# A pairwise-interaction tower on one core: two more units transposed, one instruction for a unit's products, and part of the late sums on GpSimd

### What does this kernel compute?

```python
II, JJ = np.triu_indices(32, k=1)
e = jnp.stack([tbl_f[ids[:, f]] for f in range(32)], axis=1)   # 1024 x 32 x 64
z = jnp.sum(e, axis=-1)
outer = jnp.einsum('bpd,pde,bpe->bp', e[:, II, :], kernels, e[:, JJ, :])
h = jnp.concatenate([z, outer, dense_ctx], axis=1)             # 1024 x 544
h = jnp.maximum(h @ W_top1 + b_top1, 0.0)                      # 512
h = jnp.maximum(h @ W_top2 + b_top2, 0.0)                      # 256
y = h @ W_top3                                                 # 1
```

### Which lines change?

Two of the summed squares, (2, 8) and (5, 12), are computed transposed: 14 units are across and 17 summed, which makes seven fold groups instead of six. The other small units are cut anew so that the products of every unit are one DVE instruction of 1024 columns, through a broadcast or strided view of x, where seven units had two. Each tile has its own schedule: tile 0, tiles 1 to 3, 4 to 6, and 7. ACT takes 160 pairs in tile 0 (152 before), 174 in tiles 1 to 3 (163 before), 159 in tiles 4 to 6 and 157 in tile 7; where it takes all 16 pairs of a unit, DVE has no sum for it. In six units of tiles 4 to 6 and seven of tile 7, GpSimd adds the upper 32 columns of each of DVE's pairs to the lower 32, between its gathers, and DVE reduces 32 columns instead of 64, three units later. ACT empties PSUM at places given in parts of a unit, so also between two of its pair sums. The third layer of a tile is computed and emptied along with the second layer of the next. The product slots become 6 and 8.

```diff
-R_SLOTS = 5
-T_SLOTS = 6
+R_SLOTS = 6
+T_SLOTS = 8
...
+def corner(b):
+    return upright((b, b + 2, 2), (b + 1, b + 2, 2))
+def neighbours(b):
+    return upright(*((c, c + 1, 1) for c in range(b, b + 8, 2)))
...
-SUMMED_SQUARES = [(11, 12), (10, 12), (7, 8), (6, 8), (5, 8), (4, 8), (3, 4), (2, 4), (1, 4), (0, 4), (2, 8), (5, 12)]
+SUMMED_SQUARES = [(11, 12), (10, 12), (7, 8), (6, 8), (5, 8), (4, 8), (3, 4), (2, 4), (1, 4), (0, 4)]
...
-UNITS = [upright((12, 13, 3), (14, 15, 1)), square(11, 12), square(10, 12),
-         upright((13, 14, 2), (9, 10, 2)), square(9, 12), upright((8, 9, 3), (10, 11, 1)), square(8, 12),
+UNITS = [corner(12), square(11, 12), square(10, 12),
+         corner(8), square(9, 12), neighbours(8), square(8, 12),
          square(7, 12), square(7, 8), square(6, 12), square(6, 8),
-         square(5, 12), square(5, 8), square(4, 12), square(4, 8), upright((4, 5, 3), (6, 7, 1)),
+         square(5, 12), square(5, 8), square(4, 12), square(4, 8), corner(4),
          square(3, 12), square(3, 4), square(3, 8), square(2, 12), square(2, 4), square(2, 8),
-         square(1, 12), square(1, 4), square(1, 8), upright((5, 6, 2), (1, 2, 2)), square(0, 12),
-         upright((0, 1, 3), (2, 3, 1)), square(0, 8), square(0, 4), WITHIN]
+         square(1, 12), square(1, 4), square(1, 8), corner(0), square(0, 12),
+         neighbours(0), square(0, 8), square(0, 4), WITHIN]
...
-KINDS = "SSSTSSTTTSSTSSTTSTSTSSSTTSSTSSS"
-WITHIN_AT = 10
+FIRST = {'kinds': None, 'within': 16, 'act': [3, 9, 16, 7, 6, 13, 16, 12, 0, 12, 16, 12, 14, 16, 1, 0, 7], 'pool': (), 'folds': ((16, 2), (20, 1), (26, 1), (30, 3)), 'z': 2, 'at': {}, 'ahead': {'x': 4.5, 'h': 0, 'l1': 3.0, 'l2': 6.25, 'l3': 2.0, 'fold': 4.0, 'x0': 2.25, 'x1': 4.75}}
+EARLY = {'kinds': 'STSTSSTTSTTSSSTSTTSSSTTTTSTSSSS', 'within': 10, 'act': [12, 12, 13, 16, 7, 3, 14, 11, 8, 10, 12, 10, 14, 9, 0, 14, 9], 'pool': (), 'folds': ((6, 1), (11, 1), (20, 1), (30, 4)), 'z': 2, 'at': {'h': 7, 'l1a': 13, 'l1b': 16, 'l2': 24}, 'ahead': {'x': 3.5, 'h': 3.75, 'l1': 0.25, 'l2': 1.5, 'l3': 4.25, 'fold': 0.5, 'x0': 3.25, 'x1': 1.25}}
+LATER = {'kinds': 'STTSTTTSSSSSTTSSSSSTTTSSTTSTSTS', 'within': 1, 'act': [16, 16, 16, 16, 0, 1, 4, 7, 6, 11, 14, 11, 16, 7, 0, 3, 15], 'pool': (4, 5, 8, 9, 13, 14), 'folds': ((7, 1), (10, 1), (24, 1), (30, 4)), 'z': 3, 'at': {'h': 10, 'l1a': 13, 'l1b': 17, 'l2': 21}, 'ahead': {'x': 2.0, 'h': 6.5, 'l1': 2.25, 'l2': 1.75, 'l3': 2.0, 'fold': 5.5, 'x0': 6.5, 'x1': 1.75}}
+FINAL = {'kinds': 'TSTSSTTTSSSSSTTSSSSTSTTSTTSTSTS', 'within': 2, 'act': [12, 16, 13, 3, 4, 8, 10, 16, 2, 0, 16, 16, 16, 16, 5, 1, 3], 'pool': (3, 4, 5, 6, 8, 9, 14), 'folds': ((7, 1), (10, 1), (26, 1), (30, 4)), 'z': 0, 'at': {'h': 10, 'l1a': 13, 'l1b': 17, 'l2': 21}, 'ahead': {'x': 6.25, 'h': 5.75, 'l1': 4.25, 'l2': 0, 'l3': 3.0, 'fold': 5.0, 'x0': 6.75, 'x1': 1.25}}
+SCHEDULES = [FIRST] + [EARLY] * 3 + [LATER] * 3 + [FINAL]
+X_AT = {1: (0, 1, 6, 13), 2: (-11, -6, 6, 13), 3: (-6, 0)}
+POOL_LAG = 3
+POOL_GATHERS = 8
...
-        return ([(0, s, 2 * (s + 8), 2 * (s + 8) + 1, False) for s in range(8)]
-                + [(1, s, 2 * s, 2 * s + 1, True) for s in range(8)])
+        return ([(0, s, 2 * s, 2 * s + 1, False) for s in range(8)]
+                + [(1, s, 2 * (s + 8), 2 * (s + 8) + 1, True) for s in range(8)])
...
-FIRST_ACT_PAIRS = [5, 8, 5, 14, 4, 7, 4, 13, 9, 6, 14, 10, 8, 12, 4, 6, 9, 10, 4]
-ACT_PAIRS = [9, 13, 10, 7, 10, 11, 5, 11, 8, 8, 13, 4, 4, 11, 10, 9, 7, 6, 7]
-EVACUATED_AHEAD = {'x': 4, 'h': 4, 'l1': 4, 'l2': 4, 'l3': 2, 'fold': 1}
-FIRST_FOLDS = ((12, 2), (22, 2), (30, 2))
-FOLDS = ((12, 2), (21, 2), (30, 2))
-Z_WITH = 2
-MLP_AT = {'h': 4, 'l1a': 8, 'l1b': 15, 'l2': 23, 'l3': 25}
-X_AT = {1: (-6, 1, 3, 12), 2: (-8, -1, 2, 12), 3: (-7, 2)}
 def act_pairs(t, r):
-    return FIRST_ACT_PAIRS[r] if t == 0 else ACT_PAIRS[r]
+    return SCHEDULES[t]["act"][r]
+def act_sums():
+    return [(t, r) for t in range(TILES) for r in range(SPT) if act_pairs(t, r) > 0]
+def dve_sums_after(t):
+    after = {p: [] for p in range(UPT)}
+    for r, u in enumerate(sums_in_order(t)):
+        if act_pairs(t, r) < UNIT_PAIRS:
+            lag = POOL_LAG if r in SCHEDULES[t]["pool"] else 1
+            after[min(ORDERS[t].index(u) + lag, UPT - 1)].append(r)
+    return after
+DVE_SUMS_AFTER = [dve_sums_after(t) for t in range(TILES)]
+DVE_SUMS = [(t, r) for t in range(TILES) for p in range(UPT) for r in DVE_SUMS_AFTER[t][p]]
+ACT_SUMS = act_sums()
+POOL_SUMS = [(t, r) for t in range(TILES) for r in SCHEDULES[t]["pool"]]
...
-    for n, (p, count) in enumerate(FOLDS if t else FIRST_FOLDS):
-        if n == (Z_WITH if t else 2):
-            parts[p].append(("z", t))
-        parts[p] += [("fold", t, g + k) for k in range(count)]
+    for n, (p, count) in enumerate(folds):
+        these = [("fold", t, g + k) for k in range(count)]
+        if n == SCHEDULES[t]["z"]:
+            these.insert(1 if n == 0 else 0, ("z", t))
+        parts[p] += these
         g += count
     assert g == GROUPS
     if t:
-        parts[MLP_AT["l1a"]].append(("l1", t - 1, 0))
-        parts[MLP_AT["l1b"]].append(("l1", t - 1, 1))
-        parts[MLP_AT["l2"]].append(("l2", t - 1))
-        parts[MLP_AT["l3"]].append(("l3", t - 1))
+        parts[at["l1a"]].append(("l1", t - 1, 0))
+        parts[at["l1b"]].append(("l1", t - 1, 1))
+        parts[at["l2"]].append(("l2", t - 1))
+    if t == LAST:
+        parts[folds[-1][0]].append(("l3", t - 1))
...
+def emptied():
+    lists = {}
     for t in range(TILES):
+        ahead = SCHEDULES[t]["ahead"]
         for p in range(UPT):
             for part in PARTS[t][p]:
                 if part in BANK_USES or part[0] in ("x", "h") or part == ("fold", t, GROUPS - 1):
-                    at = t * UPT + p - EVACUATED_AHEAD[part[0]]
-                    lists[max(at, 0) // UPT][at % UPT if at >= 0 else -1].append(part)
-    return lists
-EVACUATED = evacuated()
+                    name = f"x{part[2]}" if part[0] == "x" and part[1] > 2 else part[0]
+                    at = max(t * UPT + p - ahead.get(name, ahead[part[0]]), 0)
+                    tile, place = divmod(int(at), UPT)
+                    pairs, k = 0, 0
+                    if ORDERS[tile][place] in SUMMED:
+                        pairs = act_pairs(tile, sums_in_order(tile).index(ORDERS[tile][place]))
+                        k = math.ceil((at - int(at)) * pairs)
+                    if k == pairs and at > int(at):
+                        tile, place = divmod(int(at) + 1, UPT)
+                        k = 0
+                    lists.setdefault((tile, place, k), []).append((at, part))
...
+            def begin(t, r):
+                p = ORDERS[t].index(sums_in_order(t)[r])
+                pool.wait_ge(prod_done, t * UPT + p + 1)
+                mine = UNIT_PAIRS - act_pairs(t, r)
+                pairs = prod[:, (t * SPT + r) % R_SLOTS, 0:mine * DIM].rearrange("b (p e) -> b p e", e=DIM)
+                nc.gpsimd.tensor_tensor(pairs[:, :, 0:DIM // 2], pairs[:, :, 0:DIM // 2], pairs[:, :, DIM // 2:DIM],
+                                        ALU.add).then_inc(begun, 1)
+            def gathers_ahead(t, r):
+                return min((t + 1) * FEATURES + POOL_GATHERS + ORDERS[t].index(sums_in_order(t)[r]), TILES * FEATURES)
             pool.wait_ge(ids_in, 16)
             for t in range(TILES):
                 before = t - X_SLOTS
                 if before >= 0:
                     pool.wait_ge(prod_done, (before + 1) * UPT)
                 for n in range(FEATURES):
+                    for unit in POOL_SUMS:
+                        if gathers_ahead(*unit) == t * FEATURES + n:
+                            begin(*unit)
                     f = FEATURES - 1 - n
                     nc.gpsimd.indirect_dma_start(
                         x[:, t % X_SLOTS, f * DIM:(f + 1) * DIM], None, tables[f],
                         bass.IndirectOffsetOnAxis(ap=ids_sb[:, t, f:f + 1], axis=0)).then_inc(
                             gathered[t % X_SLOTS][n // (2 * GATHER_DUOS)], 16)
+            for unit in POOL_SUMS:
...
+                if gathers_ahead(*unit) == TILES * FEATURES:
+                    begin(*unit)
...
+                    if t:
+                        layer3()
...
-            def sum_unit(t, p):
-                u = ORDERS[t][p]
-                r = sums_in_order(t).index(u)
-                mine = UNIT_PAIRS - act_pairs(t, r)
-                dve.wait_ge(prod_done, t * UPT + p + 1)
-                nc.vector.tensor_reduce(
-                    h_in[:, t % 2, SUM_AT[u]:SUM_AT[u] + mine],
-                    prod[:, (t * SPT + r) % R_SLOTS, 0:mine * DIM].rearrange("b (p e) -> b p e", e=DIM),
-                    X_AXIS, ALU.add).then_inc(dve_summed, 1)
+            def sum_unit(t, r):
+                p, wide = ORDERS[t].index(sums_in_order(t)[r]), DIM
+                if r in SCHEDULES[t]["pool"]:
+                    dve.wait_ge(begun, POOL_SUMS.index((t, r)) + 1)
```

(135 more changed lines are left out.)

### Where does the old version spend its time?

How to read it: one execution, slowest core, us unless ns; L and a number is a source line. 1 busy time by engine, 2 the same in 40 slices (tenths; PEclk the granted TensorE clock), 3 DMA queues, 4 the chain that set the end, 5 groups by cost and what they waited for, 6 DMA issues and landing times.

```text
span 421.7 us, 12357 instructions
## 1 busy us (share of the span) xinstructions
PE 375.5 (89%) x4237; PEld 267.2 (63%) x4237; DVE 373.9 (89%) x463; ACT 344.9 (82%) x2669; POOL 242.4 (57%) x262
## 2 busy tenths in 40 slices
PE   0267889799979999899997999899997999899997
PEld 0135556568748777477766677477765687477756
DVE  0149998999999989999999999999999999999993
ACT  0137886799888997998799987998799987998894
POOL 5777777777777777777777777777774000000000
PEclk9998999999998999999999999999999999999999
DMA  3878311111111111111111111111111000000000
GB/s 102 284 292 299 106 30 25 31 27 30 28 28 29 26 30 26 31 28 28 28 28 29 28 30 27 30 28 29 27 28 23 2 2 2 2 3 2 2 2 0
DMA packets 12049, 19.35 MB, mean 46 GB/s; under 512 B 6730, under 2 KB 6738, under 8 KB 11219
## 3 DMA queue, kind: packets, MB, share of 16 engines
q0 software_dynamic: 8192, 8.40, 10.1%
q1 hardware_dynamic: 3794, 10.17, 6.8%
HBM read 18.55 MB, written 0.00 MB: 44 GB/s over the span
## 4 chain that ended last, share of the span: by engine, by line
PE 61%; DVE 21%; issue 10%; ACT 3%; POOL 2%; DMA 2%; DVEq 0%
PE y L461 21%; PE y L449 16%; DVE prod L657 11%; PE bank L499 8%; PE acc L481 8%; DVE prod_t L636 5%; DVE h_in L614 4%; PE bank L506 3%; ACT prod L691 3%; POOL x L393 2%; DMA x<-in_tbl_dram,ids_sb 1%; PE y L430 1%; PE y L499 1%; PE bank L513 1%; DMA ids_sb<-in_ids_dram 1%
## 5 line engine op out<-in xcount | busy, mean ns | idle before, releaser
L691 ACT ACTIVATE prod<-prod 128x64 f32<-128x64 f32 x1293 | 308.8, 243 | 1.6 <-DVE prod L657 1.5
L393 POOL DMA_INDIRECT x<-in_tbl_dram,ids_sb x256 | 241.7, 944 | 79.8 <-issue 77.1
L691 ACT ACTIVATION_READ_ACCUMULATOR prod<-prod 128x1 f32 x1293 | 245.0, 189 | 0.0
L657 DVE TENSOR_TENSOR prod<-y,x 128x1024 f32<-128x1024 f32 (+2 forms) x192 | 174.3, 948 | 29.7 <-PE y L461 29.4
L461 PE MATMUL y<-k_sb,xt 64*128 64x512 f32 (+4 forms) x1024 | 166.3, 452 | 16.7 <-DVE prod L657 12.6
L636 DVE TENSOR_TENSOR prod_t<-y,xt 128x1024 f32<-128x1024 f32 x96 | 116.7, 1215 | 8.4 <-PE y L449 8.3
L461 PEld LDWEIGHTS y<-k_sb,xt 64*128 64x128 f32 x1024 | 81.4, 190 | 63.0 <-issue 27.2
L449 PEld LDWEIGHTS y<-xt,k_sb 64*128 64x128 f32 x1536 | 97.3, 191 | 26.9 <-issue 11.7
L449 PE MATMUL y<-xt,k_sb 64*128 64x128 f32 x1536 | 106.0, 280 | 2.4 <-DVE prod L657 2.4
L614 DVE TENSOR_REDUCE h_in<-prod 128x6 f32<-128x384 f32 (+9 forms) x152 | 96.9, 642 | 0.0
L481 PE MATMUL acc<-prod_t,picks 128*32 128x256 f32 x768 | 46.4, 381 | 0.1
(11 more groups left out here) (38 smaller groups left out, 53.6 us busy)
## 6 DMA issues: line engine op xcount, KB each, us to landing
x<-in_tbl_dram,ids_sb POOLq DMA_INDIRECT x256, 2.4
k_sb<-in_L_rec_kernels_dram SPq DMA_DIRECT2D x2, 1024.0 KB, 4.9
k_sb<-in_L_rec_kernels_dram SPq DMA_DIRECT2D x1, 2048.0 KB
k_sb<-in_L_rec_kernels_dram SPq DMA_DIRECT2D x1, 1792.0 KB, 12.2
k_sb<-in_L_rec_kernels_dram SPq DMA_DIRECT2D x1, 1280.0 KB
w<-in_W_top_dram SPq DMA_DIRECT2D x1, 1280.0 KB
k_sb<-in_L_rec_kernels_dram SPq DMA_DIRECT2D x1, 512.0 KB, 4.1
w<-in_W_top_dram SPq DMA_DIRECT2D x1, 512.0 KB
```

The lines of the kernel that those rows point to most:

```text
L393: nc.gpsimd.indirect_dma_start(x[:, t % X_SLOTS, f * DIM:(f + 1) * DIM], None, tables[f], bass.IndirectOffsetOnAxis(ap=ids_sb[:, t, f:f + ...
L657: done = nc.vector.tensor_tensor(made[:, :, cols], from_y[:, :, cols], both.to_broadcast([128, 2, count * DIM]), ALU.mult)
L691: done = nc.scalar.activation(cols, cols, ACT.Copy, accum_out=h_in[:, t % 2, at:at + 1])
```

### How long did it take before?

| | before |
|---|---|
| time, median of 3 runs (us) | 423.58 (423.58 to 423.59) |
| profiled execution: its own time (us) | 423.53 |
| profiled execution: span of the core (us) | 421.7 |
| granted TensorE clock, share of full | 0.992 |
| PE busy (us, share of the span) | 375.5, 89% |
| DVE busy | 373.9, 89% |
| ACT busy | 344.9, 82% |
| GpSimd (POOL) busy | 242.4, 57% |

### What was predicted before the run?

PE was taken as the floor, about 46 us a tile. Three times 1.2 us, four times 1.8 and some 2 in the first tile make 12.8 us, plus perhaps 1 us of waits: 410 us, range 403 to 419.

### Faster or slower?

The kernel now needs 2.6% less time.

| | before | after |
|---|---|---|
| time, median (us) | 423.58 (422.92 to 423.59) | 412.44 (412.25 to 412.79) |
| profiled execution: its own time, span (us) | 423.53, 421.7 | 412.25, 410.4 |
| granted TensorE clock | 0.992 | 1.0 |
| PE busy (us, share of the span) | 375.5, 89% | 377.9, 92% |
| DVE busy | 373.9, 89% | 342.3, 83% |

The ratio of the times is 0.9739, 95% interval 0.9719 to 0.9759: 11.1 us faster. The chain that ended last is now PE for 77% (61% before), DVE for 4% (21%), ACT for 10% (3%) and issue for 3% (10%).

The account below looks back on a forecast made before the run.

Parts of the forecast that it names:

- PE as the floor: Tiles 4 to 7: PE, with 0.9 us for one more fold group, limits a tile to about 46 us; four times 1.8 gained.
- Tiles 1 to 3: Early tiles, with 98 pairs on DVE and 174 on ACT: from 47.9 to about 46.7 us, three times 1.2 us.
- Tile 0: First tile: DVE sums fewer pairs there, which gives some 2 us.
- The finer emptying: Emptying PSUM at finer places saves perhaps 1 us of waits in the whole kernel.
- DVE's load: Merged products and fewer or halved sums cut DVE's work by 4.3 us a tile, later by 6.2 us.
- The strongest way to the other side: Added fold paid seven times, late sums hold product slots: a tile takes 48.5 us, kernel 428 us; chance of slower 0.08.

### Why the prediction came true in its total, and which of its steps did not

**The total.** Forecast were 410 us and a range of 403 to 419; the kernel takes 412.44 us, 11.1 us less than before. The later tiles came out by the mechanism that was forecast. That the rest of the sum fits is partly luck: tiles 1 to 3 were to give 3.6 us and lost 0.6, tile 0 was to give 2 and gave 5.0.

**The main cause.** The kernel works through eight tiles of 128 samples. In tiles 4 to 7 it gained 7.2 us: the stretches in which the tile waited on DVE are gone, among them one wait of PE for a product of 1.74 us in each tile, and PE's own work is all that is left. A tile takes 46.0 us instead of 47.9. Most of that is GpSimd's adds, which halve the rows that DVE sums, and the later place of these sums: without the adds, and with the sums one unit behind their product instead of three, the kernel takes 416.92 us, 4.5 us more, and these four tiles are 4.5 us longer. In tile 0, 5.0 us (74.96 to 70.01): DVE set it before, and 40 pair sums fewer on DVE are about 2.2 us of the gain (with them put back the tile takes 72.18 us). ACT's pair sums set it now, and it can keep up because it empties the transposed x between two of them: with every emptying at a unit's start tile 0 takes 74.13 us, most of its gain is gone, and up to 1.4 us of that is PE's lower clock after a wait for an emptying.

**PE as the floor: right.** "About 46" was the forecast for the later tiles, from PE's busy time and one more fold group, and they take 45.95 to 46.25 us. Four times 1.8 us was forecast, 7.2 us in all, and 7.2 us was measured. PE's busy time rose by 0.2 to 0.5 us a tile (from 45.7) and not by the 0.9 us of a fold group; the forecast had allowed for that by taking 1 us of the busy time before as pipelining, and no run tests this allowance by itself.

**Tiles 1 to 3: the step that failed.** The forecast took about 46 busy us of PE and of ACT as what sets a tile, plus a little: 46.7 us, a gain of 3.6 us over three tiles. They lost 0.6 us. ACT's load as a whole wasn't the reason: it is busy for 44.5 to 45.4 us in them, less than forecast. The chain of waits of tile 3 after the change begins so (start us, us, what):

```profile
168.44 0.10 DVE h_in L701
...
169.07 1.22 DVE prod L741
...
170.79 0.55 issue
171.33 0.41 DVE h_in L701
171.74 1.14 DVE prod L741
...
172.93 1.14 PE y L542 x8
174.06 1.07 PE acc L562 x16
175.13 1.12 PE y L530 x16
...
176.53 0.33 DVE h_in L701
176.85 1.14 DVE prod_t L720
...
178.04 1.16 PE y L542 x16
179.20 1.79 PE y L530 x32
```

For its first 9.6 us, from 168.4 to 178.0, the tile follows DVE's products and sums with their gaps, but for 3.3 us of PE in between, while PE is busy for 8.8 us of the 9.6; from then on it follows PE alone, for 38.4 us. A tile's length isn't the largest busy time but the sum of the stretches, each with its own slowest engine. That PE can't work ahead of DVE because only three PSUM slots lie between them is the likely reason; no run had another number of slots. Tile 1 begins in the same way, on DVE from 71.7 to 81.2 us; from 111.0 to 127.1 us, over the end of tile 1 and the start of tile 2, the chain follows ACT's pair sums up to the next emptying of x, so there it is ACT after all that leads, by the order of its work. The schedule with the adds would have helped here too: put into tile 3 it made that tile 46.14 us, but it held up the gathers behind it, and the next tile took 53.09 us.

In the same step the forecast took 47.9 us for every tile before, and tiles 1 and 2 took 49.1 and 48.7 us.

**Tile 0: too small.** About 2 us were forecast for the sums that DVE is spared, and 5.0 us were gained. The 2 us were about right for those sums (2.2 us measured, in a tile that scatters by 0.75 us). With them put back the tile is still 2.8 us shorter than before; how these divide over the finer emptying, the merged products, the new shares, and a lower clock that only the kernel before had in this tile, was not taken apart.

**The finer emptying: too small.** It was put at 1 us. With every emptying rounded to a unit's start the kernel took 419.74 us, 7.3 us more, of which 4.1 in tile 0, 2.5 in tiles 1 and 2, and 0.75 in tile 4. That is an upper bound, as the tables were made for the finer places, and some of it is the clock: all seven executions of that kernel had a granted clock of 0.996 or less, and all four of the changed one 1.0.

**DVE's load: right in kind, wrong in worth.** The forecast counted 4.3 us less a tile, later 6.2 us, from the durations of single instructions. Its busy time fell by 2.0 to 3.3 us in tiles 1 to 3 and by 4.1 to 4.5 us in tiles 4 to 6. One reason is that neighbouring instructions overlap, and a sum of durations counts that twice: a product of 1.22 us began at 207.10 us in the kernel before, and the next instruction at 208.23, 0.09 us before its end. And a fall in load is not by itself a gain: in the kernel before, with only the products merged into one instruction a unit, DVE's busy time of a steady tile fell by 0.35 us and the tile's length by 0.06 us, the kernel's by 1.0 us. In the changed kernel, two instructions instead of one for the products of seven units cost 0.7 us, hardly more than the scatter.

The Trainium skill's page "Perfetto Trace Analysis", section "Identifying the Most-Contended Engine", takes the engine with the highest occupancy as the one to work on first. DVE had it before, 48.47 of 50 us. The runs agree in part: GpSimd's adds with the later sums took 2.1 us off DVE's busy time in tile 5 (44.0 to 41.9) and made the tile 1.3 us shorter, while merged products took 0.35 us off it in tile 4 of the kernel before and made that tile 0.06 us shorter. The Trainium skill's same page, section "Optimization Strategy", says that in some kernels the most-contended engine changes over time. The chains bear that out, even within a tile: DVE leads for most of the first 9.6 us of tile 3, PE for the other 38.4.

**The strongest way to the other side**, a tile of 48.5 us because the sums left to GpSimd come late behind its gathers and hold product slots, 428 us in all, didn't happen in the schedule as given: tile 5 took 46.25 us, and its chain has no GpSimd in it. Its mirror image is real: with the adds put one tile earlier it was the gathers that came late behind the adds.

### What carries over to other kernels?

When three engines are each busy for over 90% of a stretch and are tied by a few slots, don't take the largest busy time as what the stretch can reach: read the chain piece by piece, and add up the stretches by the engine that leads each. Here, work taken from an engine counted only where that engine led; where it did, even a slow helper paid (1282 ns on GpSimd to save DVE some 530 ns of 1208). And where one in-order engine both does bulk work and frees the buffers that others wait for, the place of the freeing among its small instructions can be worth as much as a large shift of load (here up to 7.3 us, an upper bound, against 4.5 us for GpSimd's adds). A kernel whose TensorE never waits long may also gain clock: count that apart from the work that was saved.

### What did the runs show of the hardware?

- GpSimd's adds didn't slow DVE. Between 55 and 195 us, without adds, a product took 1216 ns; between 200 and 340 us, with them, 1217 ns; the 27 products that overlapped an add for more than 0.3 us took 1219 ns. A sum of 12 whole pairs took 941 ns against 942 in the kernel before. The Trainium skill's page "SBUF — State Buffer", section "Who interferes with whom", says that a DVE instruction with at most one SBUF input, outside the two-port modes, doesn't contend with GpSimd. The products here of summed units read y from PSUM and x from SBUF, and the trace agrees.
- An indirect gather occupied GpSimd for 947 ns and came every 1.25 us; an add of 512 columns took 1282 ns, one of 320 columns 862 ns.
- The granted clock of PE fell from its level of 2.4 GHz to 1.2 GHz for a part of some tiles, after PE had waited: before, in tile 0, behind waits of 0.85 and 1.04 us, and in tile 2, where PE had waited 1.94 us for DVE; in the changed kernel not once until the last microseconds. Not every such wait had a fall behind it: the waits of 1.74 us in tiles 3 to 7 before had none, nor had one of 2.9 us in tile 0 of the kernel with every emptying at a unit's start, which had its fall earlier, behind a wait of 1.90 us. The first two lines (columns: stretch, its us, busy us and instructions of PE, PEld, DVE, ACT and GpSimd, granted clock, DMA share, GB/s) are 30 to 40 us before and after; the other two are from the kernel with the schedules of tiles 3 and 4 exchanged, where PE waited for gathers from about 215 us on.

```profile
30.00:40.00 10.00, 8.11 (x86) 6.43 (x84) 9.35 (x12) 7.90 (x65) 7.56 (x9) 0.83 0.78 292
```

```profile
30.00:40.00 10.00, 7.73 (x99) 5.96 (x100) 10.00 (x12) 9.82 (x80) 7.56 (x9) 1.00 0.79 287
```

```profile
215.00:220.00 5.00, 2.04 (x22) 1.99 (x24) 0.53 (x2) 1.03 (x2) 3.78 (x5) 0.82 0.15 28
220.00:230.00 10.00, 9.35 (x106) 6.62 (x103) 8.92 (x11) 10.00 (x83) 7.55 (x8) 0.92 0.14 28
```

The kernel before with merged products had such a fall in tile 3, which took 48.51 us against 47.88 for the next tiles, about 0.6 us. Whole executions of the kernel before put it higher: six with a granted clock of 0.996 took 422.5 to 423.0 us, eleven with 0.992 took 423.5 to 424.2, and three with 0.987 or 0.988 took 424.9 to 425.3, about 1.1 us a step. The profiled one had 0.992 and two falls, so a fall is a step. By these prices the two falls before are 1 to 2 us of the 11.1, an estimate; they weren't tried by themselves.
